# Reordering four engines' queues in the cross-attention and router steps of a fused decoder layer

### What is the reference?

```python
# x: (32, 56, 128), ctx: (32, 1500, 128) of which query t sees keys t-64..t, so only the first 56; 16 heads of 8
x = x + self_attention(layernorm(x))                  # causal softmax, projection with bias
q, k, v = layernorm(x) @ q_w.T + q_b, ctx @ k_w.T + k_b, ctx @ v_w.T + v_b
q, k = apply_rope(q) * 8 ** -0.5, apply_rope(k)       # x1*cos - x2*sin, x1*sin + x2*cos
x = x + (softmax(q @ k.T + mask) @ v) @ o_w.T + o_b
flat = layernorm(x).reshape(-1, 128)                  # 1792 tokens
topv, topi = top_k(flat @ gate_w + gate_b, 2)         # of 8 experts
topw = softmax(topv)                                  # needs exp(gap), gap = second - best logit
x = x + sum_e routing[:, e] * (gelu(flat @ w1[e] + b1[e]) @ w2[e] + b2[e])   # top-2 routing
```

### What does the change do?

- TensorE: the router's transposition of the normalised rows goes from the end of the even step to the middle of the next, odd one; the logits' product goes from ahead of the projections to behind them.
- VectorE: the rotary product of pair r+2 is done at the end of step r (before, that of r+1 at the head of step r). In even router steps it stands last, else ahead of the logits' chain. For cross-attention it no longer computes the normalised row, but only `shift = -mean * rstd`.
- ScalarE: computes the cross-attention's normalised row as `x * rstd + shift`, and the router's exp(gap) with Exp (before, GpSimd took e to the power gap). Its copy of the router's transposed rows moves to behind the copy of `xt`.
- GpSimd: the keys (rotary sum, spreading by head) come first in a step, and the powers for `rstd` behind them; one memset less at the start, so that the numbers of `s_pset` shift.

```diff
 # TensorE, step(u, r)
-                q = group(u, r, R_LOGIT)
-                if q is not None:
-                    pe.wait_ge(r_xtc, q + 1)
+                qc = group(u, r, R_LOGIT)
+                if qc is not None:
+                    if r == R_LOGIT:
+                        pe.wait_ge(t_b1c, 1)
+                    pe.wait_ge(r_xn, qc * 2 + 2)
+                    wait(pe, r_place, qc)
                     for n in range(2):
-                        last = nc.tensor.matmul(bank(ROUTER, n * EXPERTS, (n + 1) * EXPERTS), x3t[:, n * P:(n + 1) * P],
-                                                gate_w, start=True, stop=True)
-                    last.then_inc(r_lg, 1)
+                        last = nc.tensor.transpose(bank(ROUTER, n * P, (n + 1) * P), rows[:, (r - R_LOGIT) // 2 % 2, n, 0, 0:DIM], ident)
+                    last.then_inc(r_xt, 1)
...
                     last.then_inc(s_qkv, 1)
+                if qc is not None:
+                    pe.wait_ge(r_xtc, qc + 1)
+                    for n in range(2):
+                        last = nc.tensor.matmul(bank(ROUTER, n * EXPERTS, (n + 1) * EXPERTS), x3t[:, n * P:(n + 1) * P],
+                                                gate_w, start=True, stop=True)
+                    last.then_inc(r_lg, 1)
...
-                q = group(u, r, R_XN)
...
-                if q is not None:
-                    if r == R_XN:
-                        pe.wait_ge(t_b1c, 1)
-                    pe.wait_ge(r_xn, q * 2 + 2)
-                    wait(pe, r_place, q)
-                    for n in range(2):
-                        last = nc.tensor.transpose(bank(ROUTER, n * P, (n + 1) * P), rows[:, (r - R_XN) // 2 % 2, n, 0, 0:DIM], ident)
-                    last.then_inc(r_xt, 1)
 # ScalarE, step(u, r), behind the copy of xt
+                qc = group(u, r, R_LOGIT)
+                if qc is not None:
+                    act.wait_ge(r_xt, qc + 1)
+                    wait(act, r_lg, qc)
+                    nc.scalar.copy(x3t[:], bank(ROUTER, 0, 2 * P)).then_inc(r_xtc, 1)
+                qs = group(u, r, R_SLOT)
+                if qs is not None:
+                    act.wait_ge(r_gap, qs + 1)
+                    wait(act, r_w2, qs)
+                    nc.scalar.activation(gapexp[:], gap[:], ACT.Exp).then_inc(r_gexp, 1)
...
                     exp_half(u, 1)
+                if in_b(r + 3):
+                    act.wait_ge(s_shift, u + (4 - PAIRS))
+                    act.wait_ge(s_xt, u + 2)
+                    nc.scalar.activation(xn[:, 1 - par, :], x1[:, u + (3 - PAIRS), :], ACT.Identity,
+                                         bias=shift[:, 1 - par:2 - par], scale=rstd[:, 1 - par:2 - par]).then_inc(s_xn, 1)
...
                 if q is not None:
-                    act.wait_ge(r_xt, q + 1)
-                    wait(act, r_lg, q)
-                    nc.scalar.copy(x3t[:], bank(ROUTER, 0, 2 * P)).then_inc(r_xtc, 1)
                     act.wait_ge(r_xn, q * 2 + 2)
 # VectorE
+            def take_shift(u, r):
+                par = r % 2
+                dve.wait_ge(s_rstd, u + 4)
+                dve.wait_ge(s_xn, u + 2)
+                nc.vector.tensor_scalar(shift[:, 1 - par:2 - par], meanvar[:, 1 - par, 0:1], rstd[:, 1 - par:2 - par], -1.0,
+                                        ALU.mult, ALU.mult).then_inc(s_shift, 1)
+            def rotate(u, r):
+                if r + 2 == PAIRS:
+                    dve.wait_ge(s_late, 16)
+                dve.wait_ge(s_qkv, u + 3)
+                wait(dve, s_ropeq, u + (2 - PAIRS))
+                nc.vector.tensor_tensor(
+                    ropes[:].rearrange("p m (b t) -> p m b t", b=2), bank(QKV).rearrange("p (m b t) -> p m b t", m=4, b=2),
+                    rope.unsqueeze(2).broadcast_to([P, 4, 2, SPAD]), ALU.mult).then_inc(s_rope, 1)
...
-                if in_b(r + 1):
-                    if r + 1 == PAIRS:
-                        dve.wait_ge(s_late, 16)
-                    dve.wait_ge(s_qkv, u + 2)
-                    wait(dve, s_ropeq, u + (1 - PAIRS))
-                    nc.vector.tensor_tensor(
-                        ropes[:].rearrange("p m (b t) -> p m b t", b=2), bank(QKV).rearrange("p (m b t) -> p m b t", m=4, b=2),
-                        rope.unsqueeze(2).broadcast_to([P, 4, 2, SPAD]), ALU.mult).then_inc(s_rope, 1)
 # behind yn
+                if in_b(r + 3):
+                    take_shift(u, r)
 # behind the second less_max
-                if front and r >= 0:
+                if in_a(r + 3) and r >= 0:
                     less_mean(u, r)
+                if in_b(r + 2) and qs is None:
+                    rotate(u, r)
 # behind hotsum
+                if in_b(r + 2) and qs is not None:
+                    rotate(u, r)
 # GpSimd, step(u, r): these two go from ahead of the keys to behind them
                 if 0 <= r + 4 < UNITS:
                     pool.wait_ge(s_var, u + 5)
                     wait(pool, s_xn, u + 3)
                     nc.gpsimd.tensor_tensor(rstd[:, par:par + 1], vareps[:, par:par + 1], neghalf[:, 0:1], ALU.pow).then_inc(s_rstd, 1)
                 q = group(u, r, R_XN)
                 if q is not None:
                     pool.wait_ge(r_var, q + 1)
                     wait(pool, r_xn, q * 2)
                     nc.gpsimd.tensor_tensor(rstd3[:], vareps3[:], neghalf[:], ALU.pow).then_inc(r_rstd, 1)
...
-                q = group(u, r, R_LOGIT)
-                if q is not None:
-
-                    pool.wait_ge(r_gap, q + 1)
-                    wait(pool, r_w2, q)
-                    nc.gpsimd.tensor_tensor(gapexp[:], euler[:], gap[:], ALU.pow).then_inc(r_gexp, 1)
```

More of the change, by code:

```diff
@@ L83, in build @@
         neghalf = sb("neghalf", [P, 2])
-        euler = sb("euler", [P, 2])
         w_self = sb("w_self", [P, 4 * DIM + 4])
@@ L123, in build @@
         rstd = sb("rstd", [P, 2])
+        shift = sb("shift", [P, 2])
         xn = sb("xn", [P, 2, DIM])
@@ L243, in build @@
         s_set, s_pset, s_cast, s_tri, s_bq = sem("s_set"), sem("s_pset"), sem("s_cast"), sem("s_tri"), sem("s_bq")
+        s_shift = sem("s_shift")
         s_stats, s_aggr, s_var, s_rstd, s_xn = (sem(f"s_{n}") for n in ("stats", "aggr", "var", "rstd", "xn"))
@@ L427, in _ @@
             sp.dma_start(early[:], io["c_early"]).then_inc(s_early, 16)
-            sp.wait_ge(s_pset, 3)
+            sp.wait_ge(s_pset, 2)
             for b in range(2):
@@ L433, in _ @@
             sp.dma_start(gate_b[:], io["gate_b"].partition_broadcast(P)).then_inc(s_wx, 16)
-            sp.wait_ge(s_pset, 4)
+            sp.wait_ge(s_pset, 3)
             for n in range(2):
@@ L763, in step @@
                     exp_half(u, 1)
+                if in_b(r + 3):
[3 more added lines that the diff above has]
+                                         bias=shift[:, 1 - par:2 - par], scale=rstd[:, 1 - par:2 - par]).then_inc(s_xn, 1)
                 if 0 <= r + 1 < UNITS:
                     if r + 1 == 0:
-                        act.wait_ge(s_pset, 7)
+                        act.wait_ge(s_pset, 6)
                     act.wait_ge(s_v, u + 2)
@@ L1128, in _ @@
             nc.gpsimd.memset(neghalf[:], -0.5).then_inc(s_pset, 1)
-            nc.gpsimd.memset(euler[:], math.e).then_inc(s_pset, 1)
             nc.gpsimd.memset(x0[:, 4:], 0.0).then_inc(s_pset, 1)
@@ L1132, in _ @@
             nc.gpsimd.memset(vbd[:], 0.0).then_inc(s_pset, 1)
-            pool.wait_ge(s_pset, 5)
+            pool.wait_ge(s_pset, 4)
             for h in range(2):
                 nc.gpsimd.memset(vbd[SPAD * h:SPAD * (h + 1), :, :, :, h, HD:HD + 1].rearrange("p r b m o -> p (r b) m o"), 1.0).then_inc(s_pset, 1)
-            pool.wait_ge(s_pset, 7)
+            pool.wait_ge(s_pset, 6)
             nc.gpsimd.memset(bias_rows[:], 0.0).then_inc(s_clear, 1)
@@ L1163, in step @@
                 par = r % 2
[L1164 to L1168, removed]
-                if q is not None:
-                    pool.wait_ge(r_var, q + 1)
-                    wait(pool, r_xn, q * 2)
-                    nc.gpsimd.tensor_tensor(rstd3[:], vareps3[:], neghalf[:], ALU.pow).then_inc(r_rstd, 1)
                 if 0 <= r + 1 < UNITS:
@@ L1187, in step @@
                                             headsel.unsqueeze(1).unsqueeze(3).broadcast_to([P, 2, HH, SEQ]), ALU.mult).then_inc(s_kbd, 1)
+                if 0 <= r + 4 < UNITS:
+                    pool.wait_ge(s_var, u + 5)
+                    wait(pool, s_xn, u + 3)
+                    nc.gpsimd.tensor_tensor(rstd[:, par:par + 1], vareps[:, par:par + 1], neghalf[:, 0:1], ALU.pow).then_inc(s_rstd, 1)
+                q = group(u, r, R_XN)
+                if q is not None:
+                    pool.wait_ge(r_var, q + 1)
+                    wait(pool, r_xn, q * 2)
+                    nc.gpsimd.tensor_tensor(rstd3[:], vareps3[:], neghalf[:], ALU.pow).then_inc(r_rstd, 1)
                 set_up_late(r)
```

### Where does the old version spend its time?

The page is one execution under the profiler, slowest core; times in us unless marked ns, Lnnn a source line. Parts: engine busy times, 40 slices in busy tenths (PEclk is TensorE's granted clock), DMA queues, the critical chain, the costliest instruction groups (busy, mean ns, idle before and its releaser), DMA issues. The chain is left out here.

```text
span 311.6 us, 10298 instructions
## 1 busy us (share of the span) xinstructions
PE 260.7 (84%) x3198; PEld 203.5 (65%) x3199; DVE 217.5 (70%) x781; ACT 182.6 (59%) x532; POOL 178.6 (57%) x200
## 2 busy tenths in 40 slices
PE   6669999999999999879888886986797999999200
PEld 5536666666667767656665664665797999999200
DVE  2767977776768788787898989456696556565151
ACT  1237888778866665855656474533665666667100
POOL 5453744353537466458787868525677754555351
PEclk9959999999999999998999999569999999999855
DMA  6994000000000000001010000002323322221182
GB/s 154 298 325 120 3 2 0 0 0 0 3 15 18 13 9 17 12 7 35 19 33 24 26 18 16 32 0 66 83 67 95 88 69 65 63 60 40 34 268 68
DMA packets 19024, 17.66 MB, mean 57 GB/s; under 512 B 2901, under 2 KB 14601, under 8 KB 18984
## 3 DMA queue, kind: packets, MB, share of 16 engines
q1 hardware_dynamic: 15050, 11.54, 14.1%
q0 software_dynamic: 2304, 3.98, 3.9%
q10 hardware_dynamic: 1630, 1.65, 1.9%
HBM read 11.93 MB, written 5.94 MB: 57 GB/s over the span
## 5 line engine op out<-in xcount | busy, mean ns | idle before, releaser
L1186 POOL TENSOR_TENSOR kbd<-qkt,early 128x896 f32<-128x896 f32 x32 | 54.1, 1690 | 1.3
L1167 POOL TENSOR_TENSOR rstd<-vareps,neghalf 128x1 f32<-128x1 f32 x32 | 18.1, 564 | 63.4 <-DVE vareps L881 63.3
L1223 POOL DMA_INDIRECT expert_out<-outrow,dest x35 | 34.6, 989 | 24.2 <-DVE weight L1100 15.8
L716 ACT ACTIVATE probs<-shifted 128x448 f32<-128x448 f32 x64 | 36.9, 577 | 16.9 <-DVE shifted L826 16.4
L1144 POOL DMA_INDIRECT expert_slots<-rows,slot x32 | 32.3, 1009 | 22.4 <-DVE slot L964 13.7
L523 PE MATMUL ps<-early,probs 128*128 128x128 f32 x256 | 42.8, 292 | 2.6 <-ACT probs L716 2.6
L821 DVE TENSOR_REDUCE top<-ps 128x16 f32<-128x896 f32 x32 | 34.9, 1090 | 9.8 <-PE ps L515 9.6
L721 ACT COPY pt<-ps 128x512 f32<-128x512 f32 x64 | 37.5, 585 | 6.1 <-PE ps L523 3.6
L826 DVE TENSOR_TENSOR shifted<-ps,top 128x448 f32<-128x448 f32 x64 | 39.5, 619 | 2.0 <-DVE top L821 0.2
L797 ACT ACTIVATE hidt<-ps,w_now 128x128 f32<-128x128 f32 x140 | 40.1, 376 | 0.1
L678 PE MATMUL ps<-xgt,w_now 128*128 128x128 f32 x280 | 37.9, 278 | 0.6 <-ACT xgt L791 0.4
(11 more groups left out here) (179 smaller groups left out, 540.5 us busy)
## 6 DMA issues: line engine op xcount, KB each, us to landing
w<-in_w SPq DMA_DIRECT2D x1, 2048.0 KB, 10.2
later_rows<-expert_slots SPq DMA_DIRECT2D x25, 65.0 KB, 1.8
context<-in_ctx SPq DMA_DIRECT2D x32, 28.0 KB
y<-expert_out ACTq DMA_DIRECT2D x4, 224.0 KB
y<-expert_out SPq DMA_DIRECT2D x4, 224.0 KB
x<-in_x SPq DMA_DIRECT2D x2, 336.0 KB
early_rows<-expert_slots SPq DMA_DIRECT2D x10, 65.0 KB, 1.9
expert_out<-outrow,dest POOLq DMA_INDIRECT x35, 2.3
```

The costliest lines, as they stand in the source:

```text
L716: nc.scalar.activation(probs[:, h, :, 0:SEQ], shifted[:, h, :, :], ACT.Exp).then_inc(s_exp, 1)
L1186: nc.gpsimd.tensor_tensor(kbd[:, 1 - par, :, :, :], keys.unsqueeze(2).broadcast_to([P, 2, HH, SEQ]), headsel.unsqueeze(1).unsqueeze(3).bro ...
L1223: nc.gpsimd.indirect_dma_start(ybuf, bass.IndirectOffsetOnAxis(ap=dest[:, n:n + 1], axis=0), outrow[:, n, :], None, bounds_check=2 * YROWS ...
```

### What were the times without the change?

| | before |
|---|---|
| median of 3 runs | 311.74 us |
| profiled execution, its own time | 313.3 us |
| span of its trace | 311.6 us |
| mean granted clock of TensorE | 0.932 |
| TensorE matmul busy | 260.7 us (84%) |
| VectorE busy | 217.5 us (70%) |
| ScalarE busy | 182.6 us (59%) |
| GpSimd busy | 178.6 us (57%) |

### What happened to the run time?

Run time went up by 0.98%.

| | before | after |
|---|---|---|
| median, us | 311.77 (311.50 to 312.03) | 315.69 (313.02 to 319.19) |
| ratio | | 1.0098, 95% interval 1.0051 to 1.0146 |
| span of the profiled execution | 311.6 | 311.3 |
| TensorE matmul busy | 260.7 | 254.8 |
| VectorE busy | 217.5 | 211.4 |

The kernel is slower by about 1%, where 3% faster was forecast. The ratios in this document leave out executions that lie over 1.5% above the fastest of the same kernel, here that of 319.19 us; the median of the other three is 314.80. Two things make the two spans a poor measure of the change: the profiled execution of the kernel before took 313.3 us, 1.5 us over its median, and that of the kernel after was the shortest of its four (313.02 us).

A forecast was written before the change was run, and what follows sets the result against it. Where cross-attention and router overlap, TensorE was taken to idle 2.4 us a double step, in waits for ScalarE's rows and for yn. Half of 2.6 us kept, 1.3 over seven double steps, gives 9 us: 302.7 us, between 298 and 308.

The forecast's parts named there:

- that GpSimd's new order moves waits that lie on no path: On GpSimd, keys ahead of the powers: the moved waits were held to lie on no path; no size given.
- that taking the router's transposition behind the normalised rows off the end of the long step keeps half of the waits: Router beside cross-attention: TensorE's 1.6 us wait for ScalarE's rows goes; half of 2.6 us kept, 1.3 a double step.
- the wait for yn: TensorE's transposition of yn waits for VectorE, 1.0 us each, three times; perhaps 0.4 us of it goes.
- Size of the gain in the router's steps: Where cross-attention and router overlap, about 130 to 220 us: 1.3 us a double step, seven give 9 us.
- That everything behind shifts by the gain: Behind the seven double steps everything shifts by their 9 us, since expert tiles start on the router's last slots.
- The rival named in the prediction: ScalarE's added normalisation delays copies of transposed probabilities by 0.4 us in 18 cross-attention steps: 319 us; slower, chance 0.06.
- self-attention's steps are filled by TensorE: Self-attention steps: TensorE fills them, so they should not move.

### Why was the prediction wrong?

Forecast were 302.7 us; measured 315.69 against 311.77 (ratio 1.0098, 1.0051 to 1.0146), and 313.89 against 310.77 when it was run again.

**Why no gain came.** The part from which the gain was to come, taking TensorE's transposition of the router's rows off the end of the long step, brought nothing by itself (0.9983, 0.9955 to 1.0011): TensorE met the wait for ScalarE again further on in its own queue.

**Main cause of the slowdown.** GpSimd now spreads the keys (1.69 us) at the head of its step, and that meets small VectorE operations that stand ahead of the step's maximum, which VectorE then finishes only when GpSimd is done (the hold, below). An addition to two numbers per partition took 1.59 us instead of 0.17, a comparison of 32 numbers per partition 1.56 instead of 0.19, and a normalised row of the start 1.70 instead of 0.35. Where the router works beside the attention, long and short steps alternate. The two long steps of the trace with a hold of 1.5 us and more take 9.92 and 9.84 us, the two without one 8.24 and 8.08, and the fifth, with three holds of 0.3 to 0.5 us, 9.27. With GpSimd's old order put back in the otherwise whole change the kernel took 311.4 us instead of 313.9 (0.36% over the kernel before instead of 0.82%); with the rotary product back at the head of the step, where each of the five long steps met the hold, it took 316.6. The start of the kernel has a large share of it: the first maximum comes at 18.37 to 18.92 us in the five traces with the keys first and at 17.27 to 17.93 in the three with the old order.

The Trainium skill, "SBUF — State Buffer", section "Who interferes with whom", says that GpSimd and a VectorE instruction in a two-port mode, or with two inputs in SBUF while GpSimd's reads SBUF, take turns on a shared port pair, whichever began first holding it for its whole instruction. The trace agrees as far as it goes: the three held operations begin after the keys and end 0.02 to 0.09 us after them, and the maximum, a reduction out of PSUM, kept its 1.08 us beside the keys at 178.89. In which mode the two with one input ran, no run here shows.

**The order alone costs nothing that was measured.** In the kernel before with only GpSimd's order changed, the time was the same within its interval (0.9977, 0.9940 to 1.0013), although the same addition was held there for 2.5 us in all, as against 2.2 in the whole change. So the hold by itself does not make the slowdown. That it does so in the whole change because the whole change puts more of VectorE's work ahead of the maximum (the rotary product, which waits 1.0 us for the projections, then the logits' chain) is what the trace suggests and is not shown; no run took that placement away without adding another collision.

**Step that failed: that GpSimd's new order moves waits that lie on no path.** That sentence looked only at GpSimd's own waits. In the trace of before the clue was there to be read: the normalised row on VectorE took 1.02 to 1.57 us beside the keys and 0.38 us in the median of all 32, and it ended when they did.

```profile
171.93 1.69 POOL L1186 TENSOR_TENSOR kbd<-qkt,early 128x896 f32<-128x896 f32 x1
...
172.14 1.56 DVE L841 TENSOR_SCALAR xn<-x,meanvar,rstd 128x128 f32<-128x128 f32 x1
...
178.82 1.69 POOL L1186 TENSOR_TENSOR kbd<-qkt,early 128x896 f32<-128x896 f32 x1
...
179.57 1.02 DVE L841 TENSOR_SCALAR xn<-x,meanvar,rstd 128x128 f32<-128x128 f32 x1
```

I booked its 1.02 us as the cost of the operation, which the change would take away, and not as the sign of a collision, which the change would move to another operation.

**Step that failed: that taking the router's transposition behind the normalised rows off the end of the long step keeps half of the waits.** The wait was 1.6 us a double step (one long and one short). Alone, this part brought 0.9983 (0.9955 to 1.0011), half a microsecond by the ratio and 0.9 by the medians, not clear of noise, instead of 5 or more. TensorE waits for the same ScalarE queue some 3 us later: after the rows come an exponential, a copy of the values and the copy of the probabilities, and the next transposition of probabilities needs the last. Its wait of 3.2 us in four times is new, and that for yn went from 3.0 to 5.7; together 8.9 us instead of 9.3. In the whole change the wait for yn, of which 0.4 us a double step were to go, grew too, from 3.0 to 4.0.

**Size of the gain in the router's steps.** Forecast were 9 us for seven double steps. Steps 20 to 31 took 73.53 us instead of 76.97, and even these 3.4 us are too many: 1.8 of them lie in step 20, since long and short steps alternate differently in the two kernels. Five whole double steps, 21 to 31, took 69.01 us instead of 70.65, 0.3 us each where 1.3 were forecast. And the kernel with GpSimd's order alone changed, which is as fast as the kernel before, needs 68.57 for them.

**That everything behind shifts by the gain.** It did not. From step 31 to the sixth tile the kernel before needs 29.9 us, the one after 32.3, and when run again 36.4. Every one of the six traces with the later transposition has a stretch at half clock on the first tiles, where TensorE is the limit (2.04 us for the eight matmuls of a tile's first half, against 1.13); the two traces with the old place have it some 20 us earlier (from 193 and 194 us on, against 212 to 222), in attention steps where TensorE waits in part. This coincidence is seen in the traces only, two of the whole change and one of each other kernel. Whether it accounts for the 0.36% that remain with GpSimd's order put back was not tried.

**The rival named in the prediction**, that ScalarE's added normalisation would delay the copies, is not the cause: with that normalisation back on VectorE the ratio stayed at 1.0082. (Its price of 319 us counts 18 cross-attention steps; the kernel has 16, which would give 318.) What did hold is that self-attention's steps are filled by TensorE: they take 4.92 us in both kernels, apart from the start and from the step ahead of the maximum of step 15 (5.81 us before, 6.19 after, and 5.81 with the normalisation back on VectorE).

### What carries over to other kernels?

An operation whose length doubles or quadruples from one execution of a loop to the next may be held by another engine: look whether it ends when an instruction there ends. Before an engine's queue is reordered, look at what its long instructions will then run beside, and what stands behind those on the critical path. A wait taken out of one queue counts as a gain only up to the next instruction that depends on the same producer. And time gained ahead of a stretch bound by TensorE may be lost again when the clock's slow stretch lies in it, as these traces suggest.

### What was not expected of the hardware?

A VectorE operation on two numbers per partition can take as long as GpSimd's whole instruction on 896 (1.59 beside 1.69 us), while a neighbouring one on a single number per partition, L903 at 127.90 us in the kernel after, took 0.15 us in the middle of the keys' 127.65 to 129.34. And executions of one program differ by where the half clock falls: those of the kernel before on one chip were 307 us in span at a mean clock of 0.96 and 309.5 at 0.927, those of the whole change 311.4 at 0.948 and 314.2 at 0.932.
